# Second norm in serial halves, values before keys, tanh and gate later, and one masked key copy on GpSimd

**Trace summary.** How to read it: one execution, slowest core, us unless ns; L and a number is a source line. 1 busy time by engine, 2 the same in 40 slices (tenths; PEclk the granted TensorE clock), 3 DMA queues, 4 the chain that set the end, 5 groups by cost and what they waited for, 6 DMA issues and landing times.

```text
span 787.5 us, 30920 instructions
## 1 busy us (share of the span) xinstructions
PE 727.2 (92%) x12992; PEld 612.5 (78%) x12992; DVE 607.8 (77%) x2164; ACT 485.7 (62%) x914; POOL 338.6 (43%) x390
## 2 busy tenths in 40 slices
PE   5899999999999999999999999999999999999973
PEld 4778777888877788777788878787888778888862
DVE  5666778787878778797887879788787887878656
ACT  2586666656766556766566666666577665666610
POOL 6432335353534536344462544445263444526241
PEclk9799999999999999999999999999999999999985
DMA  5010000010100101001000101001010010100000
GB/s 163 3 29 3 2 3 3 3 29 3 29 3 2 29 3 30 3 2 30 19 13 2 29 2 29 3 3 30 2 30 2 3 30 2 30 3 16 2 15 27
DMA packets 19465, 13.04 MB, mean 17 GB/s; under 512 B 768, under 2 KB 18560, under 8 KB 19328
## 3 DMA queue, kind: packets, MB, share of 16 engines
q1 hardware_dynamic: 17600, 9.49, 4.2%
q10 hardware_dynamic: 1728, 1.59, 0.6%
HBM read 6.88 MB, written 4.19 MB: 14 GB/s over the span
## 4 chain that ended last, share of the span: by engine, by line
PE 71%; DVE 20%; issue 5%; ACT 3%; DMA 1%; POOL 1%; ACTq 0%; POOLq 0%
PE F L458 15%; PE R L416 15%; PE RET L446 8%; PE F L312 4%; DVE Z L719 4%; PE F L304 3%; PE RET L432 3%; PE F L446 3%; PE F L308 3%; DVE gate L870 2%; PE R L312 2%; PE F L305 2%; PE R L304 2%; PE R L308 2%; PE R L305 2%
## 5 line engine op out<-in xcount | busy, mean ns | idle before, releaser
L1080 POOL TENSOR_TENSOR rs<-vv,power 128x4 f32<-128x4 f32 (+1 forms) x144 | 132.2, 924 | 376.7 <-DVE vv L725 347.8
L883 DVE TENSOR_TENSOR S<-R,con 128x256 f32<-128x256 f32 (+1 forms) x224 | 126.3, 570 | 84.1 <-PE R L416 76.8
L416 PEld LDWEIGHTS R<-qd,kx 32*128 32x128 f32 x4096 | 128.7, 189 | 36.1 <-DVE S L883 18.3
L416 PE MATMUL R<-qd,kx 32*128 32x128 f32 (+3 forms) x4096 | 142.3, 276 | 6.6 <-DVE S L883 5.8
L458 PE MATMUL F<-w,hid 128*128 128x128 f32 x1024 | 122.8, 278 | 0.8 <-ACT hid L637 0.8
L613 ACT ACTIVATE S<-R 128x384 f32<-128x384 f32 x192 | 91.3, 489 | 49.8 <-PE R L416 40.6
L458 PEld LDWEIGHTS F<-w,hid 128*128 128x128 f32 x1024 | 116.7, 192 | 2.7 <-ACT hid L637 1.5
L637 ACT ACTIVATE hid<-F,f1bias 128x512 f32<-128x512 f32 x128 | 83.0, 686 | 25.4 <-PE F L308 25.3
L1076 POOL TENSOR_TENSOR X<-X,row 128x512 f32<-128x512 f32 x64 | 81.6, 1275 | 33.9 <-DVE Z L719 33.9
L572 ACT ACTIVATE v_in<-R,pbias 128x512 f32<-128x512 f32 x32 | 22.1, 690 | 107.5 <-PE R L308 107.5
L304 PE MATMUL F<-z_h,w_h 128*128 128x512 f32 x128 | 57.8, 452 | 27.3 <-DVE state_sum L878 13.7
(11 more groups left out here) (106 smaller groups left out, 1378.2 us busy)
## 6 DMA issues: line engine op xcount, KB each, us to landing
xin<-x_dram SPq DMA_DIRECT2D x16, 256.0 KB, 3.6
out_dram<-OUT SPq DMA_DIRECT2D x16, 256.0 KB, 2.7
w<-ffn_w_dram ACTq DMA_DIRECT2D x2, 512.0 KB, 7.3
wp<-proj_w_dram ACTq DMA_DIRECT2D x1, 512.0 KB, 4.9
row<-rows_dram SPq DMA_DIRECT2D x1, 512.0 KB, 9.5
con<-consts_dram SPq DMA_DIRECT2D x1, 370.0 KB, 5.3
wo_in<-reto_w_dram SPq DMA_DIRECT2D x1, 128.0 KB, 6.2
ws_in<-sign_w_dram SPq DMA_DIRECT2D x1, 64.0 KB, 7.5
```

The costliest lines, as they stand in the source:

```text
L416: mm = nc.tensor.matmul(window(R[g][:, 0:S_TILE], c), kx[quad(g), t * CHUNKS + c, :, :], queries, start=True, stop=True, skip_group_check= ...
L883: nc.vector.tensor_tensor(S[t][:, banks, 0:n], RB[:, banks, 0:n], causal, ALU.mult).then_inc(masked, 1)
L1080: nc.gpsimd.tensor_tensor(dst, src, power[:, 0:dst.shape[1]], ALU.pow).then_inc(done, 1)
```

**Starting point.**

| what | value |
|---|---|
| median of 3 runs | 788.21 us (786.58 to 789.26) |
| the profiled execution, its own time | 789.3 us |
| span of the profiled execution | 787.5 us |
| TensorE (PE) busy | 727.2 us, 92% |
| VectorE (DVE) busy | 607.8 us, 77% |
| ScalarE (ACT) busy | 485.7 us, 62% |
| GpSimd (POOL) busy | 338.6 us, 43% |
| chain that ended last | PE 71%, DVE 20%, issue 5%, ACT 3% |

**Task.**

```python
def _forward(x, ...):
    D = make_decay(Lx)                       # gamma_h ** (n - m), causal
    for i in range(2):
        ln_x = layer_norm(x, ln1_g[i], ln1_b[i])
        q, k, v, xo = jnp.split(ln_x @ proj_w[i] + proj_b[i], 4, axis=-1)
        scores = jnp.einsum('bhld,bhmd->bhlm', q, k) * D[None]
        ret = jnp.einsum('bhlm,bhmd->bhld', scores, v)
        ret = ret * jax.nn.silu(xo)
        x = x + ret @ reto_w[i] + reto_b[i]
        h = layer_norm(x, ln2_g[i], ln2_b[i])
        x = x + gelu(h @ ffn1_w[i] + ffn1_b[i]) @ ffn2_w[i] + ffn2_b[i]
    return layer_norm(x, lnf_g, lnf_b)

x = x + _forward(_layernorm(x), ...)
x = x + clip(_layernorm(x) @ sign(w).T * scale + bias, -100, 100)
```

**Modification.**

- Second norm (VectorE): each half is added, summed, aggregated and shifted before the other half begins; before, the halves were interleaved.
- TensorE projects values before keys; the semaphore counts follow.
- Masked key copies: 0 and 1 on VectorE, 2 on GpSimd (behind the inverse roots), 3 on ScalarE. VectorE's copy 0 moves from ahead of Z2's normalisation to behind the decayed queries.
- VectorE: the state sum comes ahead of the last bias and of the decayed queries; the gate moves from ahead of the first tile's masks to behind those of the second.
- ScalarE: tanh reads the projected gate input from SBUF, not from PSUM, and moves from ahead of the first gelu to behind the score copies of the second tile; the halved bias goes.

```diff
--- before.py
+++ after.py
@@ -131,7 +131,6 @@
         ws_pm = sb("ws_pm", [P, WIDTH])
         ws = sb("ws", [P, WIDTH])
         pbias = sb("pbias", [P, LAYERS * OUTS])
-        hbias = sb("hbias", [P, LAYERS])
         f1bias = sb("f1bias", [P, LAYERS * HC])
 
         xin = [sb(f"xin{s}", [P, TILES, WIDTH]) for s in range(STREAMS)]
@@ -190,6 +189,7 @@
         projected, proj_out = sem("projected"), sem("proj_out")
         kt_ok, qd_ok, kd_ok, kx_act, kx_dve, x0_ok = (
             sem(n) for n in ("kt_ok", "qd_ok", "kd_ok", "kx_act", "kx_dve", "x0_ok"))
+        kx_pool = sem("kx_pool")
         tanh_ok = sem("tanh_ok")
         tm_t, vt_ok, vb_ok, vx_ok = sem("tm_t"), sem("vt_ok"), sem("vb_ok"), sem("vx_ok")
         scored, masked, copied, ret_done = sem("scored"), sem("masked"), sem("copied"), sem("ret_done")
@@ -207,10 +207,11 @@
         PARAMS_IN = 16 * 5
 
 
-        PREP_W, PREP_B, PREP_ALL = 1, 3, 11
+        PREP_W, PREP_B, PREP_ALL = 1, 2, 9
         PREP_POOL = 2 * 3
         IDENTITY = ACT.Identity
-        KX_DVE = 3
+        KX_DVE = 2
+        V_DONE, K_DONE, XO_DONE = 2, 3, 4
 
         def window(ap, c):
 
@@ -403,10 +404,11 @@
                     if t == 0:
                         pe.wait_ge(kx_act, r.count(1, 1))
                         pe.wait_ge(kx_dve, r.count(1, 1))
+                        pe.wait_ge(kx_pool, r.count(1, 1))
                         pe.wait_ge(qd_ok, r.count(1, 1))
                         pe.wait_ge(kt_ok, r.count(1, 1))
                         pe.wait_ge(vt_ok, r.count(1, 1))
-                        pe.wait_ge(tanh_ok, r.count(1, 1))
+                        pe.wait_ge(proj_out, r.count(2, 2))
                     else:
                         pe.wait_ge(masked, r.count(MASKS, 2 * t))
                         pe.wait_ge(copied, r.count(COPIES, 2 * t))
@@ -472,8 +474,8 @@
 
 
                 if has_r:
+                    project(r, 2)
                     project(r, 1)
-                    project(r, 2)
                 if tail is not None:
                     z4_transposes()
                 if has_r:
@@ -566,7 +568,9 @@
             def projection(r, n):
 
 
-                act.wait_ge(projected, r.count(OUTS, n + 1))
+                act.wait_ge(projected, r.count(OUTS, V_DONE if n == 2 else XO_DONE))
+                if n == 3 and r.past():
+                    act.wait_ge(gate_ok, r.count(1, 0))
                 at = r.layer * OUTS + n
                 src = by_tile(R[n])
                 nc.scalar.activation((v_in, xo_in)[n - 2][:, :, :], src, IDENTITY,
@@ -578,19 +582,18 @@
 
                 def tanh():
 
-                    nc.scalar.activation(th[:, :, :], by_tile(R[OUTS - 1]), ACT.Tanh, scale=0.5,
-                                         bias=hbias[:, ly:ly + 1]).then_inc(tanh_ok, 1)
+                    act.wait_ge(proj_out, r.count(2, 2))
+                    nc.scalar.activation(th[:, :, :], xo_in[:, :, :], ACT.Tanh, scale=0.5).then_inc(tanh_ok, 1)
 
                 def keys(j):
 
-                    if j == KX_DVE:
+                    if j == QUAD - 1:
                         act.wait_ge(kd_ok, r.count(1, 1))
                         if r.past():
                             act.wait_ge(scored, r.count(TILES, 0))
                     ins = nc.scalar.activation(kx[:, :, j, :], kd[:, :, :].rearrange("p t (c n) -> p (t c) n", c=CHUNKS),
                                                ACT.Copy, scale=con[:, C_JM + j:C_JM + j + 1])
-                    if j == QUAD - 1:
-                        ins.then_inc(kx_act, 1)
+                    ins.then_inc(kx_act, 1)
 
                 def values():
 
@@ -647,15 +650,13 @@
                 if tail is not None:
                     last_transposed()
                 if has_r:
-                    for j in range(KX_DVE, QUAD):
-                        keys(j)
+                    keys(3)
                     projection(r, 3)
                     values()
                 if has_f:
                     z2_high()
                 if has_r:
                     keys_by_token()
-                    tanh()
                 if has_f:
                     gelu(0)
                     gelu(1)
@@ -670,6 +671,7 @@
                 if has_r:
                     copy_scores(1, 0)
                     copy_scores(1, 1)
+                    tanh()
                     spread_values()
                     input_normalise(r)
                     copy_scores(2, 0)
@@ -762,9 +764,6 @@
                                         ALU.add).then_inc(prep, 1)
                 nc.vector.tensor_tensor(f1bias[:, :], F[0][:, LAYERS * OUTS:LAYERS * (OUTS + HC)],
                                         col[:, COL_F1B:COL_F1B + LAYERS * HC], ALU.add).then_inc(prep, 1)
-                dve.wait_ge(prep, PREP_ALL - 1)
-                nc.vector.tensor_scalar(hbias[:, 1:2], pbias[:, 2 * OUTS - 1:2 * OUTS], 0.5, None,
-                                        ALU.mult).then_inc(prep, 1)
 
             def play(s, has_r, has_f, fin, lst, tail):
                 r, f = s.after(1), s
@@ -780,20 +779,15 @@
                 def second_norm():
 
                     dve.wait_ge(xb1, f.count(1, 1))
-                    add_retention(0)
-                    dve.wait_ge(res1, f.count(2, 1))
-                    sums(X[fst], st2, 0).then_inc(ln2, 1)
-                    add_retention(1)
-                    dve.wait_ge(ln2, f.count(6, 1))
-                    mean_and_variance(mv2, st2, 0).then_inc(ln2, 1)
-                    dve.wait_ge(res1, f.count(2, 2))
-                    sums(X[fst], st2, 1).then_inc(ln2, 1)
-                    dve.wait_ge(ln2, f.count(6, 2))
-                    shifted(vv2[:, 0:PAIR], mv2[:, 0:PAIR, :]).then_inc(ln2, 1)
-                    dve.wait_ge(ln2, f.count(6, 3))
-                    mean_and_variance(mv2, st2, 1).then_inc(ln2, 1)
-                    dve.wait_ge(ln2, f.count(6, 5))
-                    shifted(vv2[:, PAIR:], mv2[:, PAIR:, :]).then_inc(ln2, 1)
+                    for h in range(TILES // PAIR):
+                        pair = slice(h * PAIR, (h + 1) * PAIR)
+                        add_retention(h)
+                        dve.wait_ge(res1, f.count(2, h + 1))
+                        sums(X[fst], st2, h).then_inc(ln2, 1)
+                        dve.wait_ge(ln2, f.count(6, 3 * h + 1))
+                        mean_and_variance(mv2, st2, h).then_inc(ln2, 1)
+                        dve.wait_ge(ln2, f.count(6, 3 * h + 2))
+                        shifted(vv2[:, pair], mv2[:, pair, :]).then_inc(ln2, 1)
 
                 def second_normalise():
                     if f.past():
@@ -830,7 +824,7 @@
 
                 def decayed(dst, n, at):
                     b = r.layer * OUTS + n
-                    dve.wait_ge(projected, r.count(OUTS, n + 1))
+                    dve.wait_ge(projected, r.count(OUTS, K_DONE if n else 1))
                     return nc.vector.scalar_tensor_tensor(
                         out=dst[:, :, :], in0=by_tile(R[n]), scalar=pbias[:, b:b + 1],
                         in1=over_tiles(con[:, at:at + P]), op0=ALU.add, op1=ALU.mult)
@@ -844,6 +838,7 @@
                     if r.past():
                         dve.wait_ge(tm_t, r.count(2, 0))
                         dve.wait_ge(kx_act, r.count(1, 0))
+                        dve.wait_ge(kx_pool, r.count(1, 0))
                     decayed(kd, 1, C_DK).then_inc(kd_ok, 1)
 
                 def keys(j):
@@ -984,22 +979,19 @@
                     second_norm()
                 if has_r:
                     decayed_keys()
+                if has_f:
+                    second_normalise()
+                if has_r and has_f:
+                    whole_sums()
+                if tail is not None:
+                    last_bias()
+                if has_r:
+                    decayed_queries()
                     keys(0)
                 if has_f:
-                    second_normalise()
-                if has_r:
-                    decayed_queries()
-                if tail is not None:
-                    last_bias()
-                if has_r and has_f:
-                    whole_sums()
+                    low_part(f, z2_l, F2, z2_h, z2_hok, z2_lok)
                 if has_r:
                     keys(1)
-                if has_f:
-                    low_part(f, z2_l, F2, z2_h, z2_hok, z2_lok)
-                if has_r:
-                    keys(2)
-                    gates()
                 if has_r and not has_f:
                     other_biases()
                 if has_r:
@@ -1013,6 +1005,7 @@
                 if has_r:
                     mask_diagonal(1, 0)
                     mask_diagonal(1, 1)
+                    gates()
                 if fin is not None:
                     final_normalise()
                 from_input = has_r and not r.final and r.after(1).layer == 0
@@ -1053,17 +1046,15 @@
             dve.wait_ge(prep_pe, 1)
```

(34 more changed lines are left out.)

**Predicted.** TensorE was taken as nearly full where the change acts, its regular wait being for z_h. 788.2 + 8.5 (later z_h) + 7 (late tanh) - 5 (gain) gave about 799 us; predicted 798, range 779 to 812.

**Outcome.**

| | before | after |
|---|---|---|
| median | 788.58 us (786.58 to 789.26, 4 runs) | 819.8 us (817.84 to 820.7, 4 runs) |
| span of the profiled execution | 787.5 us | 816.0 us |
| PE / DVE / ACT / POOL busy | 727.2 / 607.8 / 485.7 / 338.6 us | 741.1 / 613.0 / 485.8 / 382.5 us |

What follows compares the result with a forecast made beforehand.

Steps and rivals of the forecast that it cites:

- The serial norm makes kd 0.5 us late.: VectorE's second norm: serial halves last some 2.75 us against 2.23 interleaved, so the decayed keys kd come about 0.5 us later.
- For VectorE that cancels against the key copy that left its place ahead of Z2.: VectorE ahead of Z2: the later kd cancels against the key copy that no longer stands there.
- GpSimd's copy falls on Z2, and z_h is about 0.25 to 0.3 us late, by ScalarE's queue.: ahead of z_h: 0.5 less 0.26 slack; 0.3 us per ordinary turn, 0.25 with last bias; 31 turns, some 8.5 us.
- Nothing for the start-up.: start-up ahead of the regular turns: the sum 788.2 + 8.5 + 7 - 5 held no term for it.
- The late tanh costs 0.45 us in the 16 turns that normalise the input.: ScalarE, tanh behind the second tile's score copies: about 0.45 us lost in each of 16 turns, 7 us.
- that chain as a risk: VectorE: the gate, waiting for the late tanh, may hold up later sums in its fullest turns; no separate size.
- 5 us in the change's favour: VectorE: one key copy less and the earlier state sum, set against the waiting gate, leave a gain of 5 us.

**Why the prediction was wrong.**

The prediction said slower, at 798 us with a range of 779 to 812; the kernel took 819.8. The direction held, the size did not.

**The main cause.** VectorE's way to the second norm's output Z2, and with it TensorE's first feed-forward product, got longer twice. All times here count from a turn's first residual add, which begins that norm. The decayed keys kd start 0.54 us later (2.77 us, 2.23 before), nearly all of it by the serial halves (2.70 with them alone), and GpSimd's new key copy of 1.59 us stretches Z2 from 1.11 to 1.85 us. One key copy less ahead of Z2 pays for the first only, so z_h, the high part of the transposed Z2, which the first feed-forward product reads, starts 0.76 us late in an ordinary turn (5.82, 5.06 before). Held back until Z2 was done, the copy left Z2 at 1.11 us, though it then fell on VectorE's later work and the kernel took 838.8 us. On the kernel before, the serial norm alone cost 14 us (802.5 us) and the GpSimd copy alone 21 us (809.9 us). Taken out of the kernel after, with VectorE's copies back in their old places, the copy was worth 9 us (810.5 us); the norm interleaved again, with the copy left in place, was worth 10 (809.6 us). The rest, mostly the late tanh and gate (4 to 5 us when they alone were put back), is some 7 us. These parts do not add up to the 31 us; the copy and the norm act on one chain.

The terms of the sum, one by one:

- *The serial norm makes kd 0.5 us late.* Right: 0.47 on the kernel before by itself, 0.54 in the kernel after.
- *For VectorE that cancels against the key copy that left its place ahead of Z2.* Right for the start of Z2, 3.43 us after the first residual add against 3.42. This was the wrong thing to stop at: it holds for where Z2 starts, not for where it ends.
- *GpSimd's copy falls on Z2, and z_h is about 0.25 to 0.3 us late, by ScalarE's queue.* This step failed, by its size. I never gave the copy a duration. A scale by a per-partition operand of a 128x512 tile on GpSimd stood in the trace of before at 1.64 us (the second layer's projection weights, in the start-up), against 0.61 us for a clip between two constants. At 1.59 us the copy covers all of Z2, and ScalarE's queue, on which I had put the delay, is not what z_h waits for: it idles 0.48 us for the transposes of Z2. With the GpSimd copy taken back and the order kept, ScalarE ran without a gap from its own key copy to z_h, and z_h was only 0.1 us late (5.17): that is all its queue was worth. Ordinary turns lose 0.75 us ahead of their first scores, not 0.3. Turns in which VectorE also adds the last product's bias lose 0.55, not 0.25.
- *Nothing for the start-up.* A missing term. In the first turn GpSimd reaches the copy only after its weight splitting and two row adds of 2.48 us together, at 23.84 us, and TensorE idles for it (below, the kernel after and then the first scores of the kernel before):

```profile
23.84 1.56 POOL L1125 TENSOR_SCALAR kx<-kd,con 128x512 f32<-128x512 f32 x1
...
25.64 1.93 PE L418 MATMUL R<-qd,kx 32*128 32x128 f32 x32 [3.85 <-issue]
```

```profile
21.91 1.73 PE L416 MATMUL R<-qd,kx 32*128 32x128 f32 x32
```

  The first scores start 3.7 us later (21.91 before), and the whole start-up is 4.7 us longer (42.6 against 37.9). In the five experiments with the copy on GpSimd the first scores started at 25.5 to 26.1 us, in the three without it at 21.7 to 21.9.
- *The late tanh costs 0.45 us in the 16 turns that normalise the input.* Right in kind, wrong in place. In the two of four turns that do so, the time from the first scores to the gated product grew by 0.16 and 0.00 us. The loss sits in one that doesn't, the turn with the last bias whose next norm is taken from the new sum, at 0.47 us: VectorE's gate waits for tanh, the final normalisation and the sums follow, and TensorE waits 0.80 us ahead of the fourth tile's scores. I had named that chain as a risk and given it no price. Over the whole run 4.1 us were lost behind the first scores, where the sum had 7. Tanh and gate put back alone brought 4 to 5 us.
- *5 us in the change's favour*, for a copy less on VectorE and the earlier state sum. Not seen in the total. The state sum no longer holds TensorE, but z_h does in its stead: TensorE waits for z_h in all 32 of its first feed-forward products, 22.0 us in all, where before it waited 13.0 for z_h and 13.7 for the state sum. A copy less does help where the copies stand behind the queries: with the GpSimd copy taken back and that order kept, the first scores of turns with the last bias slipped from 8.37 to 9.17 us, and the kernel took 816.8 us. That is why undoing the copy by itself gave back only 3 us.

The same sum from the two traces: 20.8 us ahead of the first scores of 31 turns, where the prediction had 8.5; 4.1 behind them, where it had 7 less a gain of 5; 4.7 in the start-up, where it had nothing; and 1.1 less behind the last turn. That is the 28.5 us between the two spans.

On the contention the Trainium skill ("SBUF — State Buffer", section "Who interferes with whom") says that VectorE in a two-port mode, `tensor_scalar` among its operations, and GpSimd share a port pair, and that whoever issues first holds it for the whole instruction while the other fully blocks. The trace agrees that the two are in each other's way: Z2 goes from 1.11 to 1.85 us beside GpSimd's copy, which keeps its 1.59. It does not show a block for a whole instruction. Z2's four tiles in that turn, seen by tile (ns min/median/max of each):

```profile
L721 DVE TENSOR_SCALAR Z<-X,mv,rs x4: 335/521/712, 426.1 to 427.3; 128x128 f32<-128x128 f32 x4
```

In order they took 335, 712, 335 and 707 ns. Only the first began ahead of the copy (426.32 to 427.91 us), yet the third kept its length too, and the last ended at 427.98, 0.07 us behind the copy. The tiles got through inside it, at about half their rate; GpSimd's spans are rough in a profile, but here the measurement decides.

What stays open: how far the TensorE clock would fall in another mixture. With the copy and the serial norm alone the cost was 48 us, more than 14 and 21 together, because six turns of its profiled execution lost about 3 us each at 1.2 GHz; the kernel after has no such turn. Why some turns fell and others, with nearly the same waits, did not, and which of the remaining reorderings keeps the kernel after clear, was not separated. Nor were values before keys and the earlier state sum undone by themselves: that most of the last 7 us is tanh and gate rests on putting those two back.

**What to carry to other kernels.**

Before work moves to an idle engine, price it there by the same operation with the same kind of operand in the trace, and look at what the other engine does in exactly that time: 1.59 us on GpSimd cost VectorE 0.74 on the path, while the copy taken off VectorE had cost 0.49. Follow a moved chain to the end of the last step, not to its start, and look at the first turn by itself, where the helper engine may still be busy with set-up. To judge one part of a change, put its work back where it stood before: taken back to VectorE behind the queries the copy was worth 3 us, with all copies in their old places 9.

**What the runs showed of the hardware.**

- GpSimd takes 1.59 us to scale a 128x512 f32 tile by a per-partition operand (1.56 to 1.59 over 32 copies, the one of the start-up with VectorE idle among them; on the kernel before 1.70 and, with the serial norm, 1.86, where a VectorE key copy still had 0.26 and 0.43 us to run when it began), and 0.61 us to clip one of that size between two constants.
- VectorE's masked copy of 0.47 to 0.50 us took 0.81 beside GpSimd's clip and output add, 0.86 to 1.23 beside its row add and 1.32 beside its copy. Its gate took 1.75 in place of 0.69 beside GpSimd's output add. The decayed queries, which read a PSUM bank and a table in SBUF, kept their 0.73 to 0.75 us beside the row add.
- TensorE, at 2.4 GHz, fell to 1.2 for more than 4 us after a stretch in which it was busy 2.48 of 4 us, in the run with the copy and the serial norm alone; in another turn of that run it was busy 2.49 of 4 us and kept 2.4. In the start-up it stayed at 1.2 GHz from 24 to 36 us after the change (clock 0.50), where before it was granted 0.95 from 32 us on.
